# Spread key and query rows over every second partition, and a new order of all engines' pieces, in a fused transformer block

**Profile.** One profiled execution on the slowest core, in us unless ns is written; L12 is line 12 of the kernel. 1 busy time (PEld: TensorE's weight loads), 2 busy tenths in 40 slices (PEclk: granted clock), 3 DMA queues, 4 the chain that ended last, 5 costly groups with the idle time before them and its releaser, 6 DMA issues.

```text
span 441.5 us, 11637 instructions
## 1 busy us (share of the span) xinstructions
PE 353.7 (80%) x4419; PEld 238.6 (54%) x4419; DVE 336.9 (76%) x969; ACT 248.4 (56%) x600; POOL 174.8 (40%) x255
## 2 busy tenths in 40 slices
PE   0284684987898988999989898999999886898673
PEld 0222432864784576557755676476747564675320
DVE  6754778387978897899788978896799675966554
ACT  0332431773486659756875497658865891385223
POOL 4435042204222536353725473348235831033325
PEclk9997887798999999999999999999999996999859
DMA  5700594081018000910082006300630072000000
GB/s 168 172 28 0 132 159 114 6 169 41 3 43 145 26 3 5 184 49 3 4 170 63 3 4 153 57 3 3 149 62 4 4 158 51 4 4 26 0 25 24
DMA packets 26723, 26.75 MB, mean 61 GB/s; under 512 B 3884, under 2 KB 22380, under 8 KB 26668
## 3 DMA queue, kind: packets, MB, share of 16 engines
q1 hardware_dynamic: 26668, 26.01, 27.3%
HBM read 17.09 MB, written 8.91 MB: 59 GB/s over the span
## 4 chain that ended last, share of the span: by engine, by line
PE 35%; DVE 28%; DMA 22%; ACT 8%; issue 4%; POOL 1%; SPq 1%; DVEq 0%; POOLq 0%; ACTq 0%
DMA ks<-k_parts 16%; DVE xn L1067 8%; PE bank_S L682 6%; ACT scaled L867 6%; DMA k_parts<-k 5%; DVE rmax L1216 4%; PE bank_Y L627 4%; PE bank_T L574 4%; PE bank_O L701 3%; PE bank_Y L618 3%; DVE st L1037 3%; PE bank_Y L620 3%; PE bank_Y L619 3%; PE bank_T L564 2%; PE bank_T L710 2%
## 5 line engine op out<-in xcount | busy, mean ns | idle before, releaser
L867 ACT ACTIVATE scaled<-bank_Y,gms 128x128 f32<-128x128 f32 x336 | 93.7, 378 | 75.8 <-PE bank_Y L620 75.0
L682 PE MATMUL bank_S<-qx,ks 114*128 114x128 f16 (+1 forms) x1024 | 75.2, 224 | 16.9 <-DMA ks<-k_parts 9.6
L1216 DVE TRANSPOSE_TENSOR_REDUCE rmax<-bank_S 128x32 f32<-128x1024 f32 x64 | 77.3, 1229 | 6.4 <-PE bank_S L682 6.4
L682 PEld LDWEIGHTS bank_S<-qx,ks 114*128 114x128 f16 (+1 forms) x1024 | 64.0, 100 | 30.4 <-DMA ks<-k_parts 13.9
L882 ACT ACTIVATE pr<-bank_S 128x1024 f32<-128x1024 f32 x64 | 65.1, 1032 | 18.5 <-PE bank_S L682 17.8
L480 POOL TENSOR_TENSOR twos<-scaled 128x256 f32<-128x256 f32 x32 | 24.4, 761 | 96.7 <-ACT scaled L867 96.7
L466 POOL TENSOR_TENSOR rstd<-ve,mhalf 128x4 f32<-128x4 f32 x24 | 24.5, 1020 | 89.5 <-DVE ve L1045 89.5
L618 PE MATMUL bank_Y<-we_hi,xt_lo 128*128 128x512 f16 x128 | 52.3, 409 | 7.4 <-DVE odd L1145 3.0
L619 PE MATMUL bank_Y<-we_hi,xt_hi 128*128 128x512 f16 x128 | 52.0, 406 | 0.0
L620 PE MATMUL bank_Y<-we_lo,xt_hi 128*128 128x512 f16 x128 | 51.7, 404 | 0.0
L1067 DVE TENSOR_SCALAR xn<-x,mv,rstd 128x128 f32<-128x128 f32 x96 | 46.7, 575 | 5.5 <-POOL rstd L466 5.5
(11 more groups left out here) (117 smaller groups left out, 688.1 us busy)
## 6 DMA issues: line engine op xcount, KB each, us to landing
ks<-k_parts SPq DMA_DIRECT2D x16, 384.0 KB, 7.8
k_parts<-k SPq DMA_DIRECT2D x8, 432.0 KB, 2.9
q_parts<-q SPq DMA_DIRECT2D x8, 384.0 KB, 2.4
qx<-q_parts SPq DMA_DIRECT2D x16, 192.0 KB
ks<-in_k_rows SPq DMA_DIRECT2D x2, 1056.0 KB
qx<-in_q_rows SPq DMA_DIRECT2D x2, 1056.0 KB
x<-in_x SPq DMA_DIRECT2D x8, 256.0 KB, 2.9
out<-y SPq DMA_DIRECT2D x8, 256.0 KB, 2.3
```

Of the source, the lines that this page charges most:

```text
L682: last = nc.tensor.matmul(bank[s][:, c * P:(c + 1) * P], ks[pb][0:rows, c, n % 2, (n // 2) * P:(n // 2 + 1) * P], qx[pb][0:rows, c, :, n * ...
L867: last = nc.scalar.activation(scaled[f][:, t % 2, slot, :], bank[n][:, (e - first) * P:(e - first + 1) * P], ACT.Copy, scale=gms[:, t, f, ...
L1216: nc.vector.tensor_reduce(rmax[:, n // 4, :, n % 4, :], bank[s][:, :].rearrange("p (h v q) -> p h v q", v=2, q=32), AX.X, ALU.max, apply_t ...
```

**Old kernel.**

| what | value |
|---|---|
| median of 3 runs | 445.12 us (443.82 to 445.89) |
| the profiled execution's own time | 443.38 us |
| its span | 441.5 us |
| TensorE matmul busy | 353.7 us, 80% |
| VectorE busy | 336.9 us, 76% |
| ScalarE busy | 248.4 us, 56% |
| GpSimd busy | 174.8 us, 40% |
| mean granted TensorE clock | 0.945 |

**Task.**

```python
def ffn(x, wg, W, b):            # T = 4096 tokens, E = 8, C = T // E
    probs = softmax(x @ wg); idx = argmax(probs)
    mask = one_hot(idx); loc = cumsum(mask) - mask
    mask = mask * (loc < C)
    gate = sum(probs * mask)
    return gate * (W[idx] @ x + b[idx])      # zero for dropped tokens

def attn(x, w_qkv, w_out, b_out):            # H = 16 heads of 8, W = 64
    q, k, v = split(x @ w_qkv)
    # local: each query sees keys from 32 before it to 31 after it
    out_local = softmax(where(window, q @ k.T * scale, -1e9)) @ v
    # global: the keys and values of every 64th token
    out_global = softmax(q @ k[::W].T * scale) @ v[::W]
    return (out_local + out_global) @ w_out + b_out

x = x + 0.5 * ffn(layernorm(x))
x = x + attn(layernorm(x))
x = x + 0.5 * ffn(layernorm(x))
```

**Patch.** The 48 rows of split parts in `qx` and `ks` move from partitions 0 to 47 to the even partitions 0 to 94; the constant rows fill the odd partitions up to 95 and those above, in two transfers instead of one, and for `qx` wait until its first 96 rows are cleared. The two halves of `ks` get a semaphore each, so that the first logits of stage b wait for the first alone. The lists of pieces of GpSimd, TensorE, ScalarE and VectorE are put in a new order, and the lists of bank uses with them. On VectorE the layernorm of stage p goes from the start of a round to near its end, and the first `normalise` behind the split of q and k; on GpSimd `add_bias` goes from the start of a round to near its end.

```diff
@@ -60,7 +60,6 @@
 TERMS = 3
 STACK = 2 * DH * TERMS
 MROW = STACK + W
-STACKED = 2 * 16
 ROWS = MROW + 2
 SCALE = float(DH) ** -0.5
 EPS = 1e-5
@@ -78,12 +77,12 @@
 
 
 USES = {
-    "T": "a_xt b_nt e_xt g_gate c_ot0 b_lg g_loc g_gmt a_bias e_bias c_ot1 c_ot2 c_ot3 b_pgt b_vg".split(),
-    "Y0": "f_exp2 b_q b_v0 f_exp3 a_exp0 a_exp1 e_exp0 a_exp2 a_exp3 e_exp1 c_wo0 c_wo1 c_wo2 c_wo3".split(),
-    "Y1": "f_exp2 b_k b_v1 f_exp3 c_bt0 a_exp0 a_exp1 e_exp0 a_exp2 a_exp3 e_exp1 c_bt1 c_bt2 c_bt3".split(),
+    "T": "b_nt a_xt e_xt g_gate b_lg g_loc c_ot0 g_gmt a_bias e_bias c_ot1 c_ot2 c_ot3 b_pgt b_vg".split(),
+    "Y0": "b_q f_exp2 b_v0 f_exp3 a_exp0 a_exp1 a_exp2 a_exp3 e_exp0 e_exp1 c_wo0 c_wo1 c_wo2 c_wo3".split(),
+    "Y1": "b_k f_exp2 b_v1 f_exp3 c_bt0 a_exp0 a_exp1 a_exp2 a_exp3 e_exp0 e_exp1 c_bt1 c_bt2 c_bt3".split(),
     "O": "c_o0 c_o1 c_o2 c_o3 b_mt0 b_mt1".split(),
-    "S0": "c_s0 c_s2 c_s4 c_s6 b_s0 b_s2 b_s4 b_s6".split(),
-    "S1": "c_s1 c_s3 c_s5 c_s7 b_s1 b_s3 b_s5 b_s7".split(),
+    "S0": "c_s0 c_s2 c_s4 b_s0 c_s6 b_s2 b_s4 b_s6".split(),
+    "S1": "c_s1 c_s3 c_s5 b_s1 c_s7 b_s3 b_s5 b_s7".split(),
 }
 
 
@@ -241,7 +240,8 @@
         signal("k_lo_ready", 1)
         signal("q_in_dram", 16)
         signal("k_in_dram", 16)
-        signal("k_stacked", STACKED)
+        signal("k_stacked0", 16)
+        signal("k_stacked1", 16)
         signal("q_spread", 2 * 16)
         for half in range(2):
             signal(f"max_in_dram{half}", 16)
@@ -377,13 +377,13 @@
                 sp.wait_ge(sems["q_in_dram"], r.nth("q_in_dram", 16, "b"))
                 sp.nop(nofuse=True)
                 for j in range(2):
-                    sp.dma_start(qx[pb][24 * j:24 * j + 24, :, j, :], q_dram.rearrange("(c j d) t w -> j (d t) c w", c=PAIRS, j=2)[j])\
+                    sp.dma_start(qx[pb][STACK * j:STACK * (j + 1):2, :, j, :], q_dram.rearrange("(c j d) t w -> j (d t) c w", c=PAIRS, j=2)[j])\
                         .then_inc(sems["q_spread"], 16)
                 sp.wait_ge(sems["k_in_dram"], r.nth("k_in_dram", 16, "b"))
                 sp.nop(nofuse=True)
                 for v in range(2):
-                    sp.dma_start(ks[pb][0:STACK, :, v, :], k_dram.rearrange("(c jd) t w -> (jd t) c w", c=PAIRS)[:, :, v * W:v * W + SEQ])\
-                        .then_inc(sems["k_stacked"], 16)
+                    sp.dma_start(ks[pb][0:2 * STACK:2, :, v, :], k_dram.rearrange("(c jd) t w -> (jd t) c w", c=PAIRS)[:, :, v * W:v * W + SEQ])\
+                        .then_inc(sems[f"k_stacked{v}"], 16)
 
             def place_max(r):
 
@@ -409,10 +409,14 @@
 
             def constant_rows(i):
 
-                sp.dma_start(ks[i][STACK:ROWS, :, :, :].rearrange("r c v w -> r c (v w)"), k_rows.unsqueeze(1).broadcast_to([W + 2, PAIRS, 2 * SEQ]))\
-                    .then_inc(rows_loaded[i], 16)
-                sp.dma_start(qx[i][STACK:ROWS, :, :, :].rearrange("r c v w -> r c (v w)"), q_rows.unsqueeze(1).broadcast_to([W + 2, PAIRS, 2 * SEQ]))\
-                    .then_inc(rows_loaded[i], 16)
+                for dst, src in ((ks[i], k_rows), (qx[i], q_rows)):
+                    if src is q_rows:
+                        sp.wait_ge(spread_cleared[i], 1)
+                        sp.nop(nofuse=True)
+                    sp.dma_start(dst[1:2 * STACK:2, :, :, :].rearrange("r c v w -> r c (v w)"),
+                                 src[0:STACK].unsqueeze(1).broadcast_to([STACK, PAIRS, 2 * SEQ])).then_inc(rows_loaded[i], 16)
+                    sp.dma_start(dst[2 * STACK:ROWS, :, :, :].rearrange("r c v w -> r c (v w)"),
+                                 src[STACK:W + 2].unsqueeze(1).broadcast_to([W + 2 - STACK, PAIRS, 2 * SEQ])).then_inc(rows_loaded[i], 16)
 
             def body(r):
                 if r.i < 0:
@@ -424,7 +428,9 @@
                 if r.i == 1:
                     constant_rows(1)
                 if "b" in r.stages and ("f" in r.stages or "x" in r.stages):
-                    sp.wait_ge(sems["k_stacked"], r.nth("k_stacked", STACKED, "b"))
+                    sp.wait_ge(sems["k_stacked0"], r.nth("k_stacked0", 16, "b"))
+                    sp.nop(nofuse=True)
+                    sp.wait_ge(sems["k_stacked1"], r.nth("k_stacked1", 16, "b"))
                     sp.nop(nofuse=True)
                 if "f" in r.stages:
                     store(r)
@@ -454,7 +460,7 @@
             def second_buffers():
                 pool.wait_ge(sems["xn_ready0"], TILES)
                 nc.gpsimd.memset(va[1][:, :, :, :], 1.0).then_inc(buffers_ready[1], 1)
-                nc.gpsimd.memset(qx[1][0:STACK, :, :, :].bitcast(F32), 0.0).then_inc(spread_cleared[1], 1)
+                nc.gpsimd.memset(qx[1][0:2 * STACK, :, :, :].bitcast(F32), 0.0).then_inc(spread_cleared[1], 1)
 
             def hold(r, f, stage):
 
@@ -514,28 +520,27 @@
                 p, a, b, d, e, f = (s in r.stages for s in "pabdef")
                 if p:
                     rsqrt(r, 0, "p")
-                if b:
-                    add_bias(r)
+                if r.i == 0:
+                    second_buffers()
                 if f:
                     combine_all(r, "f", 2)
                     combine_all(r, "f", 3)
-                if r.i == 0:
-                    second_buffers()
                 if a:
                     combine(r, 0)
                     combine(r, 1)
                     combine(r, 2)
+                    combine(r, 3)
                 if e:
                     combine_all(r, "e", 0)
-                if a:
-                    combine(r, 3)
+                    combine_all(r, "e", 1)
+                if a:
                     rsqrt(r, 1, "a")
+                if b:
+                    add_bias(r)
+                if a:
+                    hold(r, 1, "a")
                 if d:
                     rsqrt(r, 2, "d")
-                if a:
-                    hold(r, 1, "a")
-                if e:
-                    combine_all(r, "e", 1)
 
             def first_b():
                 pool.wait_ge(weights_loaded, WEIGHTS * 16)
@@ -665,11 +670,13 @@
 
                 use = f"{stage}_s{n}"
                 s, pb = s_bank[use], r.buf(stage)
+                if n == 1 and stage == "b":
+                    pe.wait_ge(sems["k_stacked1"], r.nth("k_stacked1", 16, "b"))
                 if n == 0 and stage == "b":
-                    pe.wait_ge(sems["k_stacked"], r.nth("k_stacked", STACKED, "b"))
+                    pe.wait_ge(sems["k_stacked0"], r.nth("k_stacked0", 16, "b"))
                     pe.wait_ge(sems["q_spread"], r.nth("q_spread", 2 * 16, "b"))
                     if r.seq("b") < 2:
-                        pe.wait_ge(rows_loaded[pb], 2 * 16)
+                        pe.wait_ge(rows_loaded[pb], 4 * 16)
                         pe.wait_ge(spread_cleared[pb], 1)
 
                 if n == 0 and stage == "c":
@@ -731,44 +738,42 @@
                 g, a, b, c, e, f = (s in r.stages for s in "gabcef")
                 if c:
                     logits(r, "c", 0)
+                if b:
+                    turn(r, 1, "b_nt", "b")
+                if c:
                     logits(r, "c", 1)
+                    logits(r, "c", 2)
                 if a:
                     turn(r, 0, "a_xt", "a")
+                if b:
+                    q_k(r)
+                if c:
+                    weigh(r, 0)
                 if f:
                     experts(r, 1, "f", 2)
-                if c:
-                    logits(r, "c", 2)
-                    logits(r, "c", 3)
-                if b:
-                    turn(r, 1, "b_nt", "b")
-                if c:
-                    weigh(r, 0)
-                    weigh(r, 1)
                 if e:
                     turn(r, 2, "e_xt", "e")
-                if b:
-                    q_k(r)
+                if c:
+                    weigh(r, 1)
                 if g:
                     gate(r)
-                if c:
-                    weigh(r, 2)
-                    weigh(r, 3)
-                    weighed_turned(r, 0)
-                    logits(r, "c", 4)
-                    logits(r, "c", 5)
                 if b:
                     values(r)
+                if c:
+                    logits(r, "c", 3)
+                if b:
                     global_logits(r)
                 if f:
                     experts(r, 1, "f", 3)
                 if c:
-                    weigh(r, 4)
-                    logits(r, "c", 6)
+                    logits(r, "c", 4)
                 if g:
                     locations(r)
                 if c:
-                    weigh(r, 5)
-                    logits(r, "c", 7)
+                    weigh(r, 2)
+                    weighed_turned(r, 0)
+                    weigh(r, 3)
+                    logits(r, "c", 5)
                 if g:
                     gates_turned(r)
                 if c:
@@ -776,55 +781,59 @@
                 if a:
                     bias(r, 0, "a")
                     experts(r, 0, "a", 0)
```

(253 more changed lines are left out.)

**After the run.** The kernel now needs 3.8% less time.

The kernel after takes 427.29 us in the median of four runs (424.52 to 430.66), against 444.47 us before, in the median of four. The ratio is 0.9617, with a 95% interval of 0.9537 to 0.9697: faster by 3.8%.

A forecast was written before the change was run, and what follows sets the result against it. TensorE was taken as near its floor, with mostly its idle time to win, about 4.4 us a round of 45. Gaining 1.5 us in eight rounds, 12 us, and nothing for the start: 445 - 12 = 433 us, range 418 to 450.

The forecast's parts named there:

- The net gain of a round: Middle rounds: TensorE loses 1.5 us of its 4.4 us idle time in each of eight rounds, 12 us.
- the share of the spread rows: Transfer of ks: spread rows may make it land sooner; allowed 2 us together with first logits released by its first half.
- the early release: Stage b: the first half of ks alone releases the first logits; 2 us allowed together with the spread rows.
- TensorE's earlier demand: TensorE's new order asks for ks after some 5 us less work, mostly consuming the gain from earlier keys.
- the start: Start of the run: no gain was counted there.
- the order as the source of the gain: Seam of two rounds: new orders move one layernorm and part another from GpSimd's sums, at most 3.6 us of VectorE's time.
- the strongest way to a slower kernel: ks not faster, TensorE waits 1.5 us more in each of eight rounds, 457 us; slower by over 0.5% had chance 0.20.
- VectorE's time beside GpSimd: Seam of two rounds: layernorm pieces slowed beside GpSimd's sums; at most 3.6 us a round of VectorE's time come back.
- the two engines hold each other up: VectorE's layernorms beside GpSimd's sums: four pieces take 3.12 or 2.69 us, against 1.11 us just before.
- k leaves about 3 us earlier: Between routing and the split of q and k: layernorm and first normalise move out, so k leaves about 3 us earlier.

**Why the prediction was right in its time and wrong in its causes.**

**The time.** 433 us were forecast, with a range of 418 to 450 and 0.70 for faster; 427.29 us were measured, against 444.47 before. The net gain of a round was taken as 1.5 us, a share of TensorE's idle time. In the profiles the four steady rounds in the middle took 181.6 us before and 175.5 after, 1.5 us less each, and TensorE's idle time from 140 to 340 us fell from 19.5 to 13.0 us. So TensorE's idle time was the right place to look for the gain. That the sum came out near is luck in part: the 1.5 us were chosen, not worked out from a wait, the changes that were to give them shared the gain otherwise than forecast, and the first three intervals gave 5.8 us (126.3 to 120.4), 1.9 each.

**The main cause of the measured gain is the place of the rows in the partitions.** With that alone, in the old order and with the old single semaphore, the kernel took 432.03 us against 444.43 (ratio 0.973): 12.4 us. With the semaphore for each half it took 431.43 against 445.82. The 384 KB of a half of `ks` land in 5.3 us instead of 7.8, and TensorE's waits for them fell from 9.6 us to 2.7 (0.8 with two semaphores). The rows of `qx` moved along with those of `ks`; the two were not tried apart. The second cause is that VectorE's layernorm no longer runs beside GpSimd's sums: by itself, in the old order, that gave 7.2 us (438.62 against 445.82), and in the steady rounds it is the larger part: 3.9 us in four rounds, where the rows alone gave 2.2.

The Trainium skill, in "SBUF — State Buffer", section "Door 1: The DMA port swizzle", lets the bandwidth of a transfer depend on how many of 16 ports its partitions reach. By its table partitions 0 to 47 lie on eight of them, with up to 8 rows on one, and the even partitions from 0 to 94 lie on all 16, with at most 4 rows on one. The shorter landing here, 5.3 instead of 7.8 us for the same bytes, agrees in direction; that the ports are the reason was not tried by itself.

**The step that failed: the share of the spread rows.** They and the early release were given 2 us a round together, said to be mostly eaten by TensorE's earlier demand, and nothing was put for the start. The landing of one half fell by 2.5 us, near that size. What was wrong is where it pays. In the steady rounds TensorE waited for `ks` only 1.6 us in four rounds, although the transfer fills much of the chain there, and the rows alone made those rounds 2.2 us shorter together. But TensorE waited 4.0 us for `ks` in the rounds up to 168 us and 4.0 us once in the last round, and there the rows alone made the span 6.2 and 3.7 us shorter; some of the 6.2 may be the clock, granted 0.66 from 102 to 107 us before and 1.00 with the rows moved. A chain read from the middle of the run does not show this.

**The step that failed: the order as the source of the gain.** With the new order alone, rows on partitions 0 to 47, the kernel took 455.58 us against 445.82: 9.8 us slower. The order asks for the keys with less other work before them, and TensorE's waits for `ks` went from 9.6 to 18.7 us. The prediction named just this as the strongest way to a slower kernel, 1.5 us more wait in each of eight rounds and 457 us; the waits grew by 1.1 us a round. It did not act in the full change because the transfer became quicker: with both, the kernel is at 427.29 us, so on the new order the rows are worth 28.3 us. The waits are not the whole of the loss, though: TensorE's idle time grew by 2.2 us in all and its busy time by 9.6 us, at a mean granted clock of 0.920 instead of 0.945. The prediction had no term for the clock, and whether the longer waits lowered it is open.

**VectorE's time beside GpSimd: the mechanism right, the net too large.** The prediction read that GpSimd's sums slow the layernorm pieces, and that up to 3.6 us a round of VectorE's time could come back. In the kernel after no piece takes over 349 ns, where the slowest took 2907 before, and they are busy 26.1 us instead of 46.7. But VectorE as a whole lost only 10.5 us of busy time: the split of q, 682 ns in the median before, takes 1101 ns after, and that of k 950 instead of 684, as they now meet the sums. With the piece behind them (`kge`) the splits take 7.5 us more, so a good third of what the layernorm gave back went into the overlap at the new place. And freed time was not all time gained: with the two engines parted in the old order, 20.0 us of layernorm time went and 7.2 us of the kernel's (438.62 against 445.82), as VectorE then waited longer for the gate's product (16.8 instead of 10.9 us in 200). That the two engines hold each other up is half right for the layernorm: its pieces grew, while the sum beside them kept its 1.27 us. Beside the splits some of GpSimd's sums grew too, from 0.73 to 1.06 us.

The Trainium skill, in "SBUF — State Buffer", section "SBUF: two separate sides", states that VectorE and GpSimd share one pair of ports by an exclusive lock held for a whole instruction, taken by VectorE for operations in a two-port mode or, against a GpSimd operation that reads SBUF, with two SBUF inputs. The traces agree: four pieces take 3.16 us beside GpSimd's sums and 1.11 us alone, and the split of q, with its two inputs, 1.51 us beside a sum and 0.68 alone.

**That k leaves about 3 us earlier: too large.** In one steady round, between the end of routing's subtraction and the end of the split of k lie 222.19 - 217.81 = 4.4 us before and 215.70 - 213.13 = 2.6 us after. It is 1.8 us; the slower split took the rest back. Counted from the start of the product that makes q and k, the transfer of k is even issued later, 10.1 us behind it instead of 8.6, since the new order makes that product sooner.

**What the order brings over parting the two engines.** Nothing that these runs can show: the old order with spread rows and GpSimd held back during the layernorm took 425.90 us (ratio 0.9578, 0.9529 to 0.9628), and the full change 427.29 us (0.9617, 0.9537 to 0.9697). By one profile of each, the new order is 42.61 - 42.34 = 0.27 us a round ahead; the start of the run (41.3 instead of 39.2 us up to the first product of nt) and its end (91.7 instead of 87.9) give that back.

**What to carry to other kernels.**

When the busiest engine waits for a transfer, look at which partitions it writes, and try its rows spread over the whole height when they are fewer than 128. Read those waits in the first and last rounds too: here the transfer stood in the chain of the steady rounds, where TensorE waited 1.6 us for it in four rounds, and 8.0 of its 9.6 us of waits lay outside them. A new order and a quicker transfer must be priced together and apart, since an order that asks for data earlier is a loss until the data come earlier. Before moving pieces so that two engines no longer meet, look at what they will meet next: here two waits on GpSimd did as much, beside the spread rows, as a new order of four engines (425.90 and 427.29 us). And compare TensorE's busy time and granted clock with its waits: with one sum put back beside the layernorm, 6.9 of the 8.1 us that the span grew stood as TensorE's busy time, at a granted clock of 0.93 to 0.97 in the middle of the run, where the kernel after had 0.97 to 1.00.

**What the runs showed of the hardware that was not expected.**

A fill by GpSimd slows VectorE as its sums do, though it reads nothing. In the kernel before, in the first round, the four layernorm pieces ran beside the fill of `qx` (start us, duration us):

```profile
14.81 3.50 POOL L457 MEMSET qx<- 48x4096 f32 x1
15.48 3.48 DVE L1067 TENSOR_SCALAR xn<-x,mv,rstd 128x128 f32<-128x128 f32 x4
```

With GpSimd held back until the pieces had ended:

```profile
15.49 1.11 DVE L1070 TENSOR_SCALAR xn<-x,mv,rstd 128x128 f32<-128x128 f32 x4
16.66 1.06 POOL L456 MEMSET va<- 128x1152 f32 x1 [2.47 <-DVE xn L1070]
17.65 3.54 POOL L457 MEMSET qx<- 48x4096 f32 x1
```

The pieces start at the same time and take 1.11 us instead of 3.48, the fill takes the same 3.5 us, and the first round's products of nt come 2.4 us sooner. It is VectorE that waits here: this one wait of 2.4 us at the start is a third of the 7.2 us that parting the engines gave. Equally unexpected was that the same number of bytes to the same number of rows lands a third sooner by the choice of partitions alone (7.8 to 5.3 us).
